# Two decoder layers on one core: softmax cores loaded by batch, gathers at other steps, last residual and norm inside the expert phase

## What was changed

Both cores load one batch at a time into four slots, three batches ahead, with the identity and the masks first; q and k lie in DRAM by batch, so a row of the store is 128 words instead of 256. v lies unpadded in DRAM for the self core too, and both cores spread it on GpSimd by batch. The row of ones is set by VectorE instead of GpSimd. In rwkv both gathers of the next block come after the step-6 products. post4 is gone: ffn turns the window's output, adds the residual, normalises, turns back, and loads two blocks ahead.

```diff
-NLOAD = 7
+NLOAD = 6
+SLOTS = 4
-def load_group(eng, q6, k6, v, qk_parts, v_pad, g, loaded, pieces=range(NLOAD)):
-    s = g % 2
+def load_batch(eng, q6, k6, qk_parts, n, loaded, pieces=range(NLOAD)):
+    s = n % SLOTS
...
# phase_qkv
-                    sp.dma_start(qk_parts[pair, m // 2, :, m % 2 * 8:m % 2 * 8 + 8]
-                                 .rearrange("g a d h n -> (g d h) a n"), parts[:, s, m].bitcast(F32))\
-                        .then_inc(stored[s], 16)
+                    for half in range(2):
+                        sp.dma_start(qk_parts[2 * g + half, m // 2, :, m % 2 * 8:m % 2 * 8 + 8]
+                                     .rearrange("a d h n -> (d h) a n"),
+                                     parts[:, s, m, :, half * S:(half + 1) * S].bitcast(F32))\
+                            .then_inc(stored[s], 16)
...
# phase_core, the queue
+            sp.dma_start(consts_f32[:, 4], ident_in).then_inc(consts, 16)
+            load_batch(sp, q6, k6, qk_parts, 0, loaded)
+            load_rows(0)
+            load_batch(sp, q6, k6, qk_parts, 1, loaded)
+            load_rows(1)
+            load_batch(sp, q6, k6, qk_parts, 2, loaded)
             for n in range(B):
                 for j in range(QUADS):
-                    if n % 2 == 0 and n + 2 < B:
-                        sp.wait_ge(batch_done, n + 1)
-                        load_group(sp, q6, k6, v, qk_parts, v_pad, n // 2 + 1, loaded,
-                                   range(2 * j, min(2 * j + 2, NLOAD)))
+                    if n + 3 < B:
+                        if j == 0:
+                            sp.wait_ge(batch_done, n + 1)
+                        if j < 3:
+                            load_batch(sp, q6, k6, qk_parts, n + 3, loaded, range(2 * j, 2 * j + 2))
+                    if j == 3 and n + 2 < B:
+                        load_rows(n + 2)
...
# phase_core, GpSimd
-            nc.gpsimd.memset(k6[ROWS:ROWS + MAX_ROWS], 1.0).then_inc(ones_set, 1)
+            def spread(n):
+                pool.wait_ge(v_loaded[n % 2], 16 * (n // 2 + 1))
+                if n >= SLOTS:
+                    pool.wait_ge(batch_done, n - SLOTS + 2)
+                nc.gpsimd.tensor_copy(v[:, n % SLOTS].rearrange("p t (h c) -> p t h c", c=32)[:, :, :, 0:DH],
+                                      vx[:, n % 2].rearrange("p t (h c) -> p t h c", c=DH)).then_inc(v_spread, 1)
...
-                    if v_rows is not None and s == 1 and p == 3 and i + 1 < B // 2:
-                        spread(i + 1)
+                    if p == 3 and i * 2 + s + 1 < B:
+                        spread(i * 2 + s + 1)
...
# phase_rwkv, GpSimd
+                if s == 0 and ok(a) and a >= 1:
+                    gather(a, 1)
...
-                if s == 5 and ok(a + 1) and a >= 0:
-                    gather(a + 1, 0)
...
                 if s == 7 and ok(a + 1) and a >= 0:
-                    gather(a + 1, 1)
+                    gather(a + 1, 0)
...
# phase_experts, TensorE: around the 16 products of a block
             def body(i, s, last):
+                if not last:
+                    turn_rows(i * 2 + s + 1)
                 for m in range(NY):
                     product(i, s, m)
+                    if m == NY * 3 // 8 and not last:
+                        turn_columns(i * 2 + s + 1)
...
# phase_experts, VectorE
+            def residual(n):
+                dve.wait_ge(turned, n + 1)
...
+                nc.vector.tensor_tensor(r[:].rearrange("p t (h c) -> p t h c", c=DH),
+                                        head_ps[:].rearrange("p a (b h c) -> p (a b) h c", b=2, c=DH),
+                                        x4[:, n % 2].rearrange("p t (d h) -> p t h d", h=H), ALU.add)\
+                    .then_inc(summed5, 1)
...
                 nc.vector.tensor_tensor(acc[:, s], b_ps[:], x[:, s], ALU.add).then_inc(b_out, 1)
+                if not last:
+                    residual(n + 1)
...
-    phase_post(nc, "post4", o_T, KD, None, None, x4, a["ident"], x5, x5T)
-    phase_experts(nc, x5, x5T, a["gate_w"], a["gate_b"], a["expert_w"], a["expert_b"], a["ident"],
+    phase_experts(nc, o_T, x4, a["gate_w"], a["gate_b"], a["expert_w"], a["expert_b"], a["ident"],
                   a["out"])
```

More of the change, by code:

```diff
@@ L41 @@
 MAX_ROWS = 2
-NLOAD = 7
-def load_group(eng, q6, k6, v, qk_parts, v_pad, g, loaded, pieces=range(NLOAD)):
-    s = g % 2
+NLOAD = 6
+SLOTS = 4
+def load_batch(eng, q6, k6, qk_parts, n, loaded, pieces=range(NLOAD)):
+    s = n % SLOTS
     for piece in pieces:
-        first, count = ((0, 3), (0, 3), (3, 2), (3, 2), (5, 1), (5, 1), (0, 0))[piece]
+        first, count = ((0, 3), (3, 2), (5, 1))[piece // 2]
         rows = slice(first * DH, (first + count) * DH)
[L51 to L54, removed]
+        if piece % 2 == 0:
             eng.dma_start(q6[rows, s].bitcast(F32),
-                          qk_parts[g, 0, Q_PARTS[first]].unsqueeze(1).broadcast_to([DH, count, H, S]))\
+                          qk_parts[n, 0, Q_PARTS[first]].unsqueeze(1).broadcast_to([DH, count, H, S // 2]))\
                 .then_inc(loaded[s], 16)
         else:
-            eng.dma_start(k6[rows, s].bitcast(F32), qk_parts[g, 1, 0:count].rearrange("a d h n -> d a h n"))\
+            eng.dma_start(k6[rows, s].bitcast(F32), qk_parts[n, 1, 0:count].rearrange("a d h n -> d a h n"))\
                 .then_inc(loaded[s], 16)
@@ L186, in body @@
                 tok = at(sp, i * (2 * BLK) + s * BLK, BLK)
-                pair = at(sp, i * 2 + s, 1)
+                g = i * 2 + s
                 for m in range(4):
                     wait_apart(sp, parts_done, i * 8 + (s * 4 + m + 3), consts, 64)
-                    sp.dma_start(qk_parts[pair, m // 2, :, m % 2 * 8:m % 2 * 8 + 8]
-                                 .rearrange("g a d h n -> (g d h) a n"), parts[:, s, m].bitcast(F32))\
-                        .then_inc(stored[s], 16)
+                    for half in range(2):
[3 more added lines that the diff above has]
+                            .then_inc(stored[s], 16)
                 wait_apart(sp, v_out, i * 4 + (s * 2 + 4), consts, 64)
-                sp.dma_start(v_pad[tok, :].rearrange("(t p) c -> p t c", p=P),
-                             vp[:, s].rearrange("p t h c -> p t (h c)")).then_inc(stored[s], 16)
-            paired(sp, NBLK, body)
+                sp.dma_start(v_rows[tok, :].rearrange("(t p) c -> p t c", p=P), vp[:, s]).then_inc(stored[s], 16)
+            for n in range(NBLK):
+                body(n // 2, n % 2, n == NBLK - 1)
             for s in range(2):
-                sp.wait_ge(stored[s], NBLK // 2 * 5 * 16 + 16)
+                sp.wait_ge(stored[s], NBLK // 2 * 9 * 16 + 16)
         @block.tensor
@@ L240, in _ @@
             dve.sem_inc(v_out, 2)
-            dve.wait_ge(v_filled, 1)
+            dve.wait_ge(consts, 64)
             def body(i, s, last):
@@ L271, in _, with phase_core @@
             paired(pool, NBLK, body)
-def phase_core(nc, name, qk_parts, v_pad, ident_in, out_T, scale, window_masks=None, v_rows=None):
+def phase_core(nc, name, qk_parts, v_rows, ident_in, out_T, scale, window_masks=None):
     with Phase(nc, name) as ph:
[L281 to L289, removed]
+        q6 = ph.sb("q6", [P, SLOTS, H, S], BF16)
+        k6 = ph.sb("k6", [P, SLOTS, H, S], BF16)
+        v = ph.sb("v", [P, SLOTS, 2, H * 32])
+        vx = ph.sb("vx", [P, 2, 2, D])
+        v_set = ph.sem("v_set")
+        v_loaded = [ph.sem(f"v_loaded{s}") for s in range(2)]
+        v_spread = ph.sem("v_spread")
         consts_f32 = ph.sb("consts_f32", [P, 5, P])
@@ L307, in phase_core @@
         ones_set = ph.sem("ones_set")
-        loaded = [ph.sem(f"loaded{s}") for s in range(2)]
+        loaded = [ph.sem(f"loaded{s}") for s in range(SLOTS)]
         batch_done = ph.sem("batch_done")
@@ L334, in _, with load_rows @@
         def _(sp):
[L335 to L342, removed]
+            def load_rows(n):
+                if n >= 2:
+                    sp.wait_ge(v_spread, n - 1)
+                sp.dma_start(vx[:, n % 2], v_rows[n * S:(n + 1) * S, :].rearrange("(k p) c -> p k c", p=P))\
+                    .then_inc(v_loaded[n % 2], 16)
             sp.dma_start(consts_f32[:, 4], ident_in).then_inc(consts, 16)
@@ L384, in scores @@
                     for qt in range(2):
-                        mm = nc.tensor.matmul(s_ps[:, buf, h2, qt], q6[0:ROWS, g, h, at0 + qt * P:at0 + (qt + 1) * P],
-                                              k6[0:ROWS, g, h, at0:at0 + S], start=True, stop=not n_masks)
+                        mm = nc.tensor.matmul(s_ps[:, buf, h2, qt], q6[0:ROWS, g, h, qt * P:(qt + 1) * P],
+                                              k6[0:ROWS, g, h], start=True, stop=not n_masks)
                         if n_masks:
@@ L410, in body @@
             def body(n):
-                g, at0 = group(n)
+                g = n % SLOTS
                 for p in range(PAIRS):
@@ L416, in body @@
                         pe.wait_ge(max_done, m + 1)
```

(156 more changed lines are left out.)

69 lines of the change are left out of this document (25 added, 44 removed).

## What the kernel has to compute

```python
x = _layernorm(x + _L0_attn_ref(x, ...))    # softmax attention, 16 heads of 16
x = _layernorm(x + _L0_xattn_ref(x, ctx))   # cross attention, heads of 64
x = _layernorm(x + _L0_ffn_ref(x, ...))     # 8 experts, the best 2 per token, gelu
x = _layernorm(x + _L1_attn_ref(x, ...))    # RWKV: time mix, state, group norm, gate
x = _layernorm(x + _L1_xattn_ref(x, ctx, ctx))  # window of 128, q = x, k = v = ctx
x = _layernorm(x + _L1_ffn_ref(x, ...))     # 8 experts, weights below 0.1 dropped

# the window attention
band = jnp.abs(j - w - i) <= w
scores = jnp.where(valid, q_c @ k_c.T, big_neg)
probs = jax.nn.softmax(scores, axis=-1)
# the last mixture
gate = jax.nn.softmax(x @ gate_w + gate_b, axis=-1)
weights = gate * (gate >= 0.1)
weights = weights / where(sum(weights) == 0, 1, sum(weights))
out = sum_e weights[:, e:e+1] * (x @ expert_w[e] + expert_b[e])
```

## Where the time went without the edit

| what | value |
|---|---|
| median of the runs | 3338.23 us |
| the profiled execution: its time, its span | 3344.96 us, 3343.0 us |
| TensorE busy | 2750.3 us (82%) |
| VectorE, ScalarE, GpSimd busy | 46%, 36%, 29% |
| moved by DMA | 384.95 MB, mean 115 GB/s |
| share of DMA ffn_x<-scratch_x in the chain that ended last | 1% |

### Its profile

The page is one execution under the profiler, slowest core; times in us unless marked ns, Lnnn a source line. Parts: engine busy times, 40 slices in busy tenths (PEclk is TensorE's granted clock), DMA queues, the critical chain, the costliest instruction groups (busy, mean ns, idle before and its releaser), DMA issues. The chain is left out here.

```text
span 3343.0 us, 53793 instructions
## 1 busy us (share of the span) xinstructions
PE 2750.3 (82%) x19330; PEld 2021.9 (60%) x19330; DVE 1538.9 (46%) x2973; ACT 1191.6 (36%) x2940; POOL 981.4 (29%) x1345
## 2 busy tenths in 40 slices
PE   8577754999999997885999998378785588865998
PEld 4344433777777776775999997145454366643443
DVE  3366654555555554334000000477674366654655
ACT  2377741545545554001222221233342377740000
POOL 5422222443333433212111110554543322220000
PEclk9799987999999999976999999689897799976999
DMA  7766626111111112664555554465662655544110
GB/s 253 167 114 114 114 89 195 39 43 40 47 38 45 43 40 71 215 225 139 188 176 187 176 187 141 107 130 134 144 132 70 107 102 102 102 127 135 38 56 32
DMA packets 251625, 384.95 MB, mean 115 GB/s; under 512 B 30520, under 2 KB 188736, under 8 KB 245280
## 3 DMA queue, kind: packets, MB, share of 16 engines
q1 hardware_dynamic: 225744, 339.40, 38.8%
q10 hardware_dynamic: 19200, 25.17, 2.1%
q0 software_dynamic: 6480, 17.70, 1.8%
HBM read 267.94 MB, written 114.23 MB: 114 GB/s over the span
## 5 line engine op out<-in xcount | busy, mean ns | idle before, releaser
L1091 POOL TENSOR_TENSOR cross_probs<-cross_probs,cross_rsum 128x1024 f32<-128x1024 f32 x128 | 242.5, 1895 | 480.8 <-DVE cross_rsum L1068 480.8
L1975 PEld LDWEIGHTS moe_hT_ps<-moe_xgT,moe_w 128*128 128x128 f32 x2272 | 267.5, 194 | 5.5 <-issue 2.0
L1975 PE MATMUL moe_hT_ps<-moe_xgT,moe_w 128*128 128x128 f32 x2272 | 268.1, 277 | 1.4 <-ACT moe_xgT L2020 1.4
L2155 DVE COPY moe_y<-moe_y_ps 128x256 f32<-128x256 f32 x71 | 30.2, 425 | 494.1 <-PE moe_y_ps L1986 494.1
L1986 PE MATMUL moe_y_ps<-moe_w,moe_hT 128*128 x1136 | 257.0, 379 | 0.6 <-DVE moe_y L2155 0.6
L1014 ACT ACTIVATE cross_probs<-cross_s_ps,cross_nmax 128x256 f32<-128x256 f32 x512 | 235.6, 475 | 3.9 <-DVE cross_nmax L1062 3.9
L2268 PE MATMUL ffn_y_ps<-ffn_w,ffn_xt 128*128 128x512 f32 x512 | 234.5, 613 | 2.5 <-issue 2.4
L2028 ACT ACTIVATE moe_hT<-moe_hT_ps 128x512 f32<-128x512 f32 x142 | 84.9, 598 | 406.8 <-PE moe_hT_ps L1975 406.8
L1986 PEld LDWEIGHTS moe_y_ps<-moe_w,moe_hT 128*128 128x128 f32 x1136 | 210.3, 190 | 26.7 <-issue 1.0
L466 DVE TENSOR_REDUCE window_nmax<-window_s_ps 128x4 f32<-128x1024 f32 x128 | 156.7, 1224 | 115.6 <-PE window_s_ps L389 115.6
L466 DVE TENSOR_REDUCE self_nmax<-self_s_ps 128x4 f32<-128x1024 f32 x128 | 154.1, 1204 | 112.1 <-PE self_s_ps L385 112.1
(11 more groups left out here) (258 smaller groups left out, 5697.4 us busy)
## 6 DMA issues: line engine op xcount, KB each, us to landing
moe_w<-in_w_T SPq DMA_DIRECT2D x79, 1024.0 KB, 5.0
scratch_cross_T<-cross_o_sb SPq DMA_DIRECT2D x128, 128.0 KB, 1.8
post_o<-scratch_cross_T SPq DMA_DIRECT2D x8, 2048.0 KB, 10.2
scratch_qk_parts<-qkv_parts SPq DMA_DIRECT2D x32, 384.0 KB, 2.6
scratch_x<-post_xo ACTq DMA_DIRECT2D x24, 512.0 KB, 3.5
scratch_rwkv_parts<-rwkv_parts SPq DMA_DIRECT2D x64, 192.0 KB, 3.1
scratch_y_sorted<-moe_y SPq DMA_DIRECT2D x71, 128.0 KB, 1.7
scratch_v_pad<-qkv_vp SPq DMA_DIRECT2D x8, 1024.0 KB, 5.5
```

The source lines that it names most:

```text
L1091: nc.gpsimd.tensor_tensor(probs[:, p % 2], probs[:, p % 2], rsum[:, p % 2].unsqueeze(2).broadcast_to([P, 4, S]), ALU.mult)\
L1975: mm = nc.tensor.matmul(hT_ps[:, j % 2, c, f * P:(f + 1) * P], w1[:, j % W1_BUFS, k, (4 * c + f) * P:(4 * c + f + 1) * P], xgT[:, j % 2, k ...
```

## Forecast, written ahead of the run

TensorE (82% busy) was taken to bound the kernel, so its waits could be won: 26 + 34 - 8 - 3 + 35 + 60 = 144 us less, giving 3194 us, range 3150 to 3245.

## Timing with the edit

The kernel now needs 4.7% less time.

The median fell from 3337.78 to 3183.8 us: a ratio of 0.9534, 95% interval 0.9502 to 0.9565.

The account below looks back on a forecast made before the run.

Parts of the forecast that it names:

- The starts of the cores: Start of both softmax cores: loading one batch instead of two before anything runs takes about 13 us off each, 26 in all.
- The body of the first core: First softmax core: TensorE's six later waits for the next pair's loads, 34 us, go; spreading v costs about 8 back.
- the spreading of v: First core: v must now be spread on GpSimd inside the loop of the maxima, costing about 8 us.
- The body of the second core: Second softmax core after its start: the prediction's sum held no term for it.
- The gathers: Recurrent phase: with the gather behind two awaited products, some 5 us of each of eight blocks go; 35 us taken.
- The stores in 512-byte runs: Projection phase: stores go out in 512-byte runs instead of 1 KB, against half the bytes of v; 3 us lost.
- The strongest way to slower: Shorter runs halve the transfer rate, both cores become load-bound, about 3370 us; chance 0.02 of slower by over 1%.
- The end: Between last window output and first expert product: of 95 us, about 35 still needed, so 60 go.
- no change: Expert blocks: 16 transposes and 3.7 us of VectorE work each, offset by losing the 33 us wait for ffn_x.

## Review

### Why the prediction came out near, and which of its steps missed

**The main cause.** The whole change took 154 us off the median. The largest share comes from the two softmax cores alone: with the gathers and the last phases put back as before, the kernel still took only 3257.4 us against 3345.8, 90 us less by the ratio. About 62 us of that lie in the bodies of the cores (from the first maximum to the last output), about 27 in their starts. In the bodies, before, the loads of two batches were issued in a burst of some 13 us within one batch, and the last of them took 14 to 18 us to land, too late for the next pair: TensorE waited 34.2 us for them in the first core, and GpSimd and TensorE behind it lost 19 to 24 us in the second. By batch, the loads are spread out and land in 3 to 7 us. It is the loading by batch and not the longer lead: with two batches ahead instead of three the kernel took 3260.6 us, and no wait came back. In the first core v also lost its padding, 512 KB for two batches instead of 1024, and no run separates that from the spreading; in the second core the bytes stayed the same, and the loss went there too. The second share is the end of the program: with only the new expert phase put into the kernel before, it took 3273.8 us against 3343.3, and the stretch between the last window output and the first expert product was 61 us shorter. The third is the gathers: moved alone, they took the kernel from 3345.8 to 3332.6 us, 15 us by the ratio.

**The starts of the cores.** Forecast 13 us off each, 26 in all, as one batch is half the bytes of two; measured 10.0 and 16.8 (11 to 17 for the second over the profiles of all runs). That the sum came out at 26.8 is in part luck. Before, what TensorE waited for was the cast of the identity and the masks, whose transfers stood behind the loads; the change moves them ahead and halves the loads, and no run separates the two. The timeline of the kernel after shows what ends the start now (VectorE, self core):

```profile
108.10 13.71 DVE L447 MEMSET self_k<- 2x16384 bf16 x1 [8.90 <-issue]
...
121.84 0.23 DVE L449 CAST self_ident<-self_consts_f 128x128 bf16<-128x128 f32 x1
```

The setting of the row of ones, moved to VectorE, stands ahead of the cast that TensorE waits for, and the cast begins as it ends. In this trace the last piece of the first batch's q and k was issued at 108.23 us and landed 8.9 us later, at about 117, so an estimated 4 to 5 us of the first start now hang on that memset. What another place for it would give wasn't tried. The Trainium skill, VectorE: DVE Perf Modes, section Zero memsets can be issued as uint32 (trn2), has a memset take one cycle per element whatever the type; at the 0.96 GHz that the page's Specifications give, 16,384 elements would take an estimated 17.1 us. The row shows 13.71 us, 0.84 ns each, and the measurement decides.

**The body of the first core.** Forecast 34 us of waits gone less 8 for the spreading of v, 26; measured 38.1. The busy time and granted clock of the body, before:

```profile
133.20:461.10 327.90, 251.48 (x2557) 143.19 (x2554) 208.01 (x320) 235.29 (x448) 89.88 (x320) 0.92 0.54 102
```

and after:

```profile
123.20:413.00 289.80, 244.50 (x2556) 143.96 (x2554) 207.07 (x320) 235.19 (x448) 96.79 (x335) 0.98 0.53 107
```

The first numbers after the length are TensorE's busy us; the 0.92 and 0.98 near the end are its granted clock, and the last column is GB/s. TensorE's matmuls took 7.0 us less, because after a wait it had run for a while at the lower granted clock. Around the first of the six waits, in which TensorE stood still for 5.8 us, the clock was 1.00 (2.4 GHz) before it, 0.50 (1.2 GHz) from 207 to 210 us, when work had begun again, and 1.00 from 211 us. In the 5 us after that wait (206.9 to 211.9 us) 40 matmuls kept TensorE busy for 4.9 us; earlier in the body, at 1.00 (154.2 to 159.2 us), 48 took 4.2. Spreading v lengthened an undisturbed batch from 17.4 to 17.6 us, 3 us in 16, not 8: 34.2 + 7.0 - 3 = 38. So the forecast was 12 us short: the spreading was priced 5 us too high, and the 7 us of faster matmuls were not in the sum.

**The body of the second core.** The forecast had no gain there, since TensorE's waits showed no load; measured 24.2 (19 to 24 over the profiles of all runs). This step failed: the late load hid behind GpSimd's wait for v, whose releaser the trace calls "issue" (13.2 us). Of the 24.2 us, 7.9 are again TensorE's own matmuls (300.9 us before, 293.0 after, the granted clock 0.97 and 0.99), the rest is its idle time. When v alone was fetched ahead of q and k in the kernel before, the kernel took 3338.0 us instead of 3345.8, 6 us less by the ratio, and TensorE waited 7.6 us for k instead: the whole pair was late there too.

**The gathers.** They were to go behind the two products that TensorE awaits in each rwkv block: forecast "some 5 us of each of eight blocks", 35 us taken; measured 13.7 us in the whole change and 15 with the gathers moved alone. The 5 us per block were right, the number of blocks was not: TensorE's wait was 8.2 us in three blocks only, those in which GpSimd also split the output of a block two behind and gathered for one ahead; in the others it was about 3 us or less. The total would have said so: 38.0 us in 8 waits, the longest 8.2, is less than the 40 us that were to go, and eight waits of 8.2 would be 66.

**The stores in 512-byte runs.** Forecast 3 us lost; the last step of the projection phase came 0.6 us later (97.6 us for 97.0), which is no more than it varies by in kernels that leave this phase alone (96.3 to 97.7), so no loss is shown. The Trainium skill, DMA: Bandwidth & Descriptors, section Specifications, names 512 bytes as the least transfer at line rate. These runs are just at it, and 192 KB landed in 2.3 us where 384 KB had taken 2.6. The strongest way to slower was that the shorter runs halve the rate of the loads (to about 3370 us; its own figures, 3338 + 2 x 49 - 60, give 3376). That did not come: while the first core's loads filled the queue at its start, DMA moved 169 GB/s before (104 to 132 us) and 159 after (104 to 124 us).

**The end.** Forecast 60 us off between the last window output and the first expert product, and no change in the products; measured 60.5 and +0.4. With only the new expert phase put into the kernel before, the products took 278.5 us for 278.7. The "no change" is right as a sum, but its reason is not: 33 us of wait for the loads of ffn were to pay for the 16 transposes of each block, and TensorE had waited only 5.8 us for them. The 33 us were the share of those transfers in the chain followed back from the end, and during most of that time TensorE was working. Over the products TensorE's busy time rose by only 3.4 us (264.3 to 267.7) and its idle time fell by 3.0: the transposes cost little and little was saved.

**The sum.** 144 us were forecast, 154 measured by the medians, 164 between the profiled executions. It came near by luck, because the misses went both ways: 21 us too much for the gathers against 12, 24 and 3 too little for the two bodies and the stores.

### What to carry to other kernels

Ask of a load when it lands, not how many bytes it has: a burst on one queue makes its last piece late, and spreading the same bytes evenly can remove the wait without a longer lead. An idle engine whose releaser is "issue" just before it reads a freshly loaded tile may be waiting for that load. Before a saving per block is multiplied by the blocks, read the wait's total, its count and its longest.

### What was not expected of the hardware

A row of ones of 16,384 two-byte elements on two partitions took 13.71 us on VectorE, as long as on GpSimd (13.75 us before). A transfer of 256 KB of k landed in 16.8 us at the end of a burst and in 4.7 us when the loads were spread out.
